# Layer norm before the hidden layer with one inverse root, x normalised on ScalarE, and another order of GpSimd's work

## The edit

The two inverse roots of the second branch become one: with variance v, the product of 1/sqrt(v + e) and 1/sqrt(v/(v + e) + e) is the inverse root of v(1 + e) + e². The normalised x of the next but one group comes from one ScalarE instruction for each tile, behind the mask's copies, in place of two GpSimd instructions. GpSimd's turn is now: mask, the last step of the ternary weights of the group before, bias, the first low half of the outputs, the low halves of x, the other low halves of the outputs, and the first four steps of the weights; it waits for `dve_mt` ahead of the mask and for `dve_x1` ahead of the weights.

```diff
-            def normalise(g):
-                pool.wait_ge(S["pe_q"], CC * g)
-                for t in range(GT):
...
-                    ch.link(nc.gpsimd.tensor_tensor(xn[:, t, :], src, r.broadcast_to([P, C]), ALU.mult))
-                    nc.gpsimd.tensor_tensor(xn[:, t, :], xn[:, t, :], m.broadcast_to([P, C]), ALU.add)\
-                        .then_inc(S["xn"], 1)
-            def mask_and_bias(g):
-                pool.wait_ge(S["pe_a"], 8 * g)
+            def mask_cast(g):
+                pool.wait_ge(S["dve_mt"], g)
                 nc.gpsimd.tensor_copy(mask_bv[:, :, 0:KEYS], mask_uv[:, bass.ds(GT * g, GT), :])\
                     .then_inc(S["pool_mask"], 1)
-                bias(g)
-            def ternary(g):
+            def ternary(g, last=False):
                 pool.wait_ge(S["ld_piece"], 32 * (g + 1))
+                if not last:
+                    pool.wait_ge(S["dve_x1"], GT * g + 2)
...
+            def ternary_end(g):
                 pool.wait_ge(S["pool_mid"], 4 * (g + 1))
                 nc.gpsimd.tensor_tensor(piece_q, piece_t[:, 0:2 * PIECE], piece_q, ALU.subtract)\
                     .then_inc(S["pool_tern"], 1)
@@ GpSimd's turn
-                mask_and_bias(g + 1)
+                mask_cast(g + 1)
+                if not first:
+                    ternary_end(g - 1)
+                bias(g + 1)
+                outputs_low(g, 0, 1)
                 transpose_low(g + 1)
-                outputs_low(g)
+                outputs_low(g, 1, CC)
...
-                if not last:
-                    normalise(g + 2)
                 ternary(g)
@@ ScalarE
+            def normalise(g):
+                for t in range(GT):
+                    src = xs[:, bass.ds(GT * g + t, 1), :].rearrange("p a c -> p (a c)")
+                    nc.scalar.activation(xn[:, t, :], src, ACT.Identity, scale=ln_r[:, bass.ds(GT * g + t, 1)],
+                                         bias=ln_nmr[:, bass.ds(GT * g + t, 1)]).then_inc(S["xn"], 1)
...
                     evacuate_q(g + 1, lambda: reciprocal(g, CC - 1))
+                    if first:
+                        act.wait_ge(S["dve_lnrest"], 2)
+                    if not late:
+                        normalise(g + 2)
...
             abs_sums()
+            act.wait_ge(S["dve_lnrest"], 1)
+            normalise(1)
             act.wait_ge(S["ld_wp"], 16)
@@ VectorE, h_stats
-                ch.link(ts(v_2nd[:, :], mvbv[:, :, 1], LN_EPS, None, ALU.add))
+                ch.link(ts(v_2nd[:, :], mvbv[:, :, 1], 1.0 + LN_EPS, LN_EPS * LN_EPS, ALU.mult, ALU.add))
                 rsqrt(ch, rboth, v_2nd, nt1, GT)
-                ch.link(tt(nt1[:, 0:GT], rboth[:, :], rboth[:, :], ALU.mult))
-                ch.link(tt(v_2nd[:, :], nt1[:, 0:GT], mvbv[:, :, 1], ALU.mult))
-                ch.link(ts(v_2nd[:, :], v_2nd[:, :], LN_EPS, None, ALU.add))
-                rsqrt(ch, r2nd, v_2nd, nt1, GT)
-                ch.link(tt(rboth[:, :], rboth[:, :], r2nd[:, :], ALU.mult))
```

More of the change, by code:

```diff
@@ L251, in build @@
         nt1 = sb("nt1", TILES)
-        r2nd = sb("r2nd", GT)
         rboth = sb("rboth", GT)
@@ L531, in transpose_low, with outputs_low @@
                         .then_inc(S["xn_low"], 1)
-            def outputs_low(g):
-                for c in range(CC):
+            def outputs_low(g, first, end):
+                for c in range(first, end):
                     pool.wait_ge(S["dve_aoh"], CC * g + c + 1)
@@ L561, in _ @@
             pool.wait_ge(S["pool_zero"], 5 + HPC)
-            pool.wait_ge(S["dve_lnrest"], 1)
-            normalise(1)
             pool.wait_ge(S["ld_bc"], 64)
@@ L567, in turn @@
             def turn(g, first=False, last=False):
-                mask_and_bias(g + 1)
+                mask_cast(g + 1)
[3 more added lines that the diff above has]
+                outputs_low(g, 0, 1)
                 transpose_low(g + 1)
-                outputs_low(g)
+                outputs_low(g, 1, CC)
                 if first:
                     pool.wait_ge(S["dve_half"], 1)
-                    pool.wait_ge(S["dve_lnrest"], 2)
                     pool.wait_ge(S["kst_in"], 16 * HPC * 3)
-                if not last:
-                    normalise(g + 2)
                 ternary(g)
@@ L582, in _ @@
             turn(GROUPS - 2, last=True)
-            outputs_low(GROUPS - 1)
-            ternary(GROUPS - 1)
+            pool.wait_ge(S["dve_mt"], GROUPS)
+            ternary_end(GROUPS - 2)
+            outputs_low(GROUPS - 1, 0, CC)
+            ternary(GROUPS - 1, last=True)
+            ternary_end(GROUPS - 1)
             for half in range(2):
@@ L723, in guess_count, with group @@
                     .then_inc(S["smp_cnt"], 1)
-            def group(g, first=False, last=False):
+            def group(g, first=False, late=False, last=False):
                 exp_chunk(g, 0)
@@ L779, in _ @@
             group(0, first=True)
-            with act.Fori(1, GROUPS - 1) as g:
+            with act.Fori(1, GROUPS - 2) as g:
                 group(g)
+            group(GROUPS - 2, late=True)
             group(GROUPS - 1, last=True)
@@ L1063, in h_stats, with h_values @@
                 ch.link(last)
-                ch.link(ts(v_2nd[:, :], mvbv[:, :, 1], LN_EPS, None, ALU.add))
+                ch.link(ts(v_2nd[:, :], mvbv[:, :, 1], 1.0 + LN_EPS, LN_EPS * LN_EPS, ALU.mult, ALU.add))
                 rsqrt(ch, rboth, v_2nd, nt1, GT)
-                ch.link(tt(nt1[:, 0:GT], rboth[:, :], rboth[:, :], ALU.mult))
-                ch.link(tt(v_2nd[:, :], nt1[:, 0:GT], mvbv[:, :, 1], ALU.mult))
-                ch.link(ts(v_2nd[:, :], v_2nd[:, :], LN_EPS, None, ALU.add))
-                rsqrt(ch, r2nd, v_2nd, nt1, GT)
-                ch.link(tt(rboth[:, :], rboth[:, :], r2nd[:, :], ALU.mult))
-            def h_tile(ch, g, t):
+            def h_values(ch, g, t):
                 v = xs[:, bass.ds(GT * g + t, 1), :].rearrange("p a c -> p (a c)")
@@ L1076, in h_tile, with h_eights @@
                 ch.link(stt(v, v, rboth[:, t:t + 1], b_bc[:, :], ALU.mult, ALU.add))
+            def h_eights(ch, g, t):
+                v = xs[:, bass.ds(GT * g + t, 1), :].rearrange("p a c -> p (a c)")
                 ch.link(ts(habs.bitcast(i32), v.bitcast(i32), 0x7FFFFFFF, None, ALU.bitwise_and))
@@ L1081, in h_tile @@
                 ch.link(last)
+            def h_tile(ch, g, t):
+                h_values(ch, g, t)
+                h_eights(ch, g, t)
             def h_group_end(g):
                 copy(cand1[:, bass.ds(GT * 32 * g, GT * 32)], eights[:, 0:GT * 32]).then_inc(S["dve_h"], 1)
-            PER = 49
+            PER = 35
             def turn(g, ch, first=False, last=False):
```

## What the kernel has to compute

```python
def _layernorm(x, axis=-1, eps=1e-05):
    m = jnp.mean(x, axis=axis, keepdims=True)
    v = jnp.var(x, axis=axis, keepdims=True)
    return (x - m) / jnp.sqrt(v + eps)

def _L0_ffn_ref(x, ln_g, ln_b, w1, w2):
    ...
    h = _layernorm(x, ln_g, ln_b)          # with its own mean, variance, rsqrt(var + 1e-05)
    h = _qlinear(h, w1)                    # 8-bit activations, ternary weights
    h = jax.nn.gelu(h, approximate=False)
    out = _qlinear(h, w2)
    return out
x = x + _L0_xattn_ref(_layernorm(x, axis=-1), ctx_1024, mask_BxSxS2_bk0, ...)
x = x + _L0_ffn_ref(_layernorm(x, axis=-1), L0_ffn_ln_g, L0_ffn_ln_b, L0_ffn_w1, L0_ffn_w2)
```

## Baseline

| what | us |
|---|---|
| median of 3 runs (lowest, highest) | 961.98 (961.73, 962.05) |
| the profiled execution's own time | 960.62 |
| its span | 958.6 |
| PE busy in the span | 804.0 (84%) |
| DVE busy | 791.8 (83%) |
| ACT busy | 555.7 (58%) |
| POOL busy | 322.7 (34%) |
| one steady group, 333.70 to 398.80 | 65.10 |
| of it busy: PE, DVE, ACT, POOL | 62.08, 55.77, 31.59, 40.83 |

### Profiler output for the unedited kernel

The page is one execution under the profiler, slowest core; times in us unless marked ns, Lnnn a source line. Parts: engine busy times, 40 slices in busy tenths (PEclk is TensorE's granted clock), DMA queues, the critical chain, the costliest instruction groups (busy, mean ns, idle before and its releaser), DMA issues.

```text
span 958.6 us, 15174 instructions
## 1 busy us (share of the span) xinstructions
PE 804.0 (84%) x4784; PEld 381.3 (40%) x4784; DVE 791.8 (83%) x1918; ACT 555.7 (58%) x729; POOL 322.7 (34%) x240
## 2 busy tenths in 40 slices
PE   6799979999999999999999971199999101999998
PEld 4453443443533534534435221044444000555554
DVE  7777688889887897898887668769999888788885
ACT  3957407445355275254543564167876666888884
POOL 0173483583872954936826161000000000000000
PEclk9899999999999999999999985589999655999999
DMA  9992210312113013103121115047671002569992
GB/s 293 346 370 59 50 46 16 101 45 76 39 45 101 17 43 116 45 26 89 45 90 25 46 66 221 21 176 299 275 285 61 0 1 101 196 229 358 363 365 101
DMA packets 54584, 125.75 MB, mean 131 GB/s; under 512 B 11870, under 2 KB 25054, under 8 KB 49298
## 3 DMA queue, kind: packets, MB, share of 16 engines
q1 hardware_dynamic: 49840, 110.20, 32.7%
q10 hardware_dynamic: 4705, 15.07, 4.1%
HBM read 69.58 MB, written 46.14 MB: 121 GB/s over the span
## 4 chain that ended last, share of the span: by engine, by line
PE 51%; DVE 36%; issue 7%; ACT 4%; SPq 1%; DMA 1%; DVEq 1%; ACTq 0%; POOL 0%; POOLq 0%
PE quad L1814 12%; DVE mid L1313 10%; PE quad L1587 6%; PE quad L1482 6%; DVE m_max L1028 5%; DVE piece L1341 4%; PE quad L1804 3%; PE quad L1561 3%; PE quad L1556 3%; PE quad L1565 3%; PE quad L1553 3%; PE quad L1513 2%; PE quad L1541 2%; PE quad L1518 2%; PE quad L1532 1%
## 5 line engine op out<-in xcount | busy, mean ns | idle before, releaser
L653 ACT ACTIVATE wmix<-quad 128x512 f32<-128x512 f32 x160 | 81.8, 609 | 148.7 <-PE quad L1541 148.7
L1814 PE MATMUL quad<-wmix,piece 128*128 128x512 bf16 x512 | 116.4, 381 | 0.0
L1754 PE MATMUL quad<-wmix,stage 128*128 128x512 bf16 x512 | 114.4, 385 | 1.3 <-ACT stage L809 1.3
L537 POOL TENSOR_TENSOR stage<-late,stage 128x512 f16<-128x512 f32 x32 | 45.8, 1432 | 157.4 <-DVE stage L1051 157.4
L1028 DVE TENSOR_REDUCE m_max<-quad 128x8 f32<-128x1240 f32 x64 | 90.2, 1448 | 6.3 <-PE quad L1518 6.2
L1482 PE MATMUL quad<-wmix,stage 128*128 128x512 f16 x384 | 91.1, 393 | 0.9 <-DVE m_max L1028 0.4
L1754 PEld LDWEIGHTS quad<-wmix,stage 128*128 (+1 forms) x512 | 50.5, 99 | 61.9 <-issue 4.8
L1587 PE MATMUL quad<-stage,wmix 128*128 128x512 f16 x336 | 75.0, 379 | 0.0
L1814 PEld LDWEIGHTS quad<-wmix,piece 128*128 128x128 bf16 x512 | 49.1, 98 | 53.7 <-issue 1.1
L883 ACT COPY piece<-quad 128x2048 bf16<-128x2048 bf16 x32 | 59.6, 1863 | 17.1 <-PE quad L1804 17.1
L1513 PE MATMUL quad<-mask_b,mats 128*128 128x310 bf16 x256 | 47.3, 308 | 17.8 <-DVE m_max L1028 7.4
(11 more groups left out here) (277 smaller groups left out, 1779.4 us busy)
## 6 DMA issues: line engine op xcount, KB each, us to landing
stage<-z_spill SPq DMA_DIRECT2D x24, 1024.0 KB, 7.6
z_spill<-qst SPq DMA_DIRECT2D x24, 512.0 KB, 2.8
z_spill<-piece SPq DMA_DIRECT2D x18, 512.0 KB, 2.6
xs<-in_w ACTq DMA_DIRECT2D x8, 1024.0 KB, 9.1
piece<-in_w SPq DMA_DIRECT2D x16, 512.0 KB, 4.4
x_spill<-xs SPq DMA_DIRECT2D x8, 1024.0 KB, 3.9
qst<-x_spill SPq DMA_DIRECT2D x32, 256.0 KB, 7.7
out<-qst SPq DMA_DIRECT2D x32, 256.0 KB, 7.4
```

Of the source, the lines that this page charges most:

```text
L653: nc.scalar.activation(PT[:, c % 2, i, :], bank[i], ACT.Exp, scale=SCALE)\
L1754: last = mm(dst[:, n * GW:(n + 1) * GW], hqT[:, k, bass.ds(P * t, P)], w1T[:, k, j:j + per_bank, :], start=k == 0, stop=k == CC - 1)
L1814: last = mm(bank[4 + k % 4], q2T[:, k % 2, j, :], w2T[:, j // JP, j % JP, :], start=j == 0, stop=j == JT - 1)
```

## A guess before measuring

PE, busy 62 of 65 us in a steady group, was taken as the bound, so other engines' savings count only where PE waits. 9.4 + 5.4 + 2.8 = 17.6 us gave 944.4 us, between 940.5 and 950.5.

## Measured

Run time went down by 1.5%.

| what | before | after |
|---|---|---|
| median, us | 961.86 (959.1 to 962.05) | 945.3 (941.96 to 946.52) |
| the profiled execution's own time | 960.62 | 941.96 |
| its span | 958.6 | 940.1 |
| busy: PE, DVE, ACT, POOL | 804.0, 791.8, 555.7, 322.7 | 799.2, 752.8, 575.8, 265.6 |
| first copy of mT to the eighth (seven turns) | 465.4 | 451.8 |

The ratio is 0.985, with a 95% interval of 0.9811 to 0.9889: 16.6 us less by the medians. The profiled execution was the fastest of its four, so its span shows 18.5 us.

A forecast was written before the change was run, and what follows sets the result against it.

The forecast's parts named there:

- PE waits 1.0 us for the close of the first chunk of heads: After `h_stats`: without fourteen instructions, 5.5 us, VectorE is ready before ScalarE's reciprocal and PE runs through, saving 1.0 us a group.
- The last tile of the turn runs beside GpSimd's normalise: Turn's end: last `h_tile` beside GpSimd's normalise, PE waits 0.7 us for the sums into x; moving it saves about 0.6 us.
- ScalarE's copies of the mask become the bound: Turn's end: with `normalise` on ScalarE and VectorE ahead, the mask's copies, ending at 382.11, limit the gain to about 0.6 us.
- In the second group a 4.1 us GpSimd instruction holds a small VectorE instruction: Second group: the weights' last step holds a VectorE copy 3.96 us, PE idles 3.63; waiting for `dve_mt` saves 5.4 us once.
- the usual 1.6 us of a turn: Two waits of PE, after `h_stats` and at the turn's end, together save 1.6 us in each of six groups.
- six groups put at 9.4 us: The saving of 1.6 us in each of six groups, entered in the sum as 9.4 us.
- The last statistics save 2.8 us: The last `h_stats` stands alone on the path; fourteen links of 0.20 us save 2.8 us.
- Low halves of x some 3 us later, with 7 us to spare: Low halves of x, now some 3 us later, still have 7 us before PE reads them.
- ScalarE's new instructions: ScalarE's new 2.6 us fall in an idle stretch of 18 us.
- The strongest way to slower: Moved 4.1 us step beside the statistics holds VectorE every group, 6 times 5.4 us, about 977 us; doubted, slower at 0.05.

## Afterwards

### Why the prediction was right, and where its account was not

The kernel became 16.6 us faster by the medians, 961.86 to 945.3 (ratio 0.985, 0.9811 to 0.9889); the prediction said 944.4 us, in a range of 940.5 to 950.5. The main cause is the order of GpSimd's work. Put alone into the kernel before, with two roots and the normalising left where they were, it brought the time to 950.2 us and took 11.7 of the 13.6 us that the seven turns of the attention lost. Moving the normalising to ScalarE took 1.8 us more in the turns (453.7 to 451.9 with two roots), and the single root 2.8 us behind the last group, where the fourteen small instructions of 0.20 us that it saves stood alone on the path. The 13.6 and the 2.8 us make 16.4 of the 16.6 us.

Point by point:

- *PE waits 1.0 us for the close of the first chunk of heads, which VectorE makes only behind its statistics, and the single root frees it.* The size held: with the root alone in the kernel before, a steady turn (one of the four in the middle that are alike) went from 65.1 to 63.9 us. The cause was incomplete. GpSimd's order alone gave the same 63.9, and with two roots put back into the changed kernel the turn stayed at 63.35. Either part is enough, and the two do not add. What makes the order enough is that GpSimd now makes the first low half of the outputs ahead of the low halves of x: it then waits for VectorE and is silent beside the second root. With the low halves of x first again, and two roots, four instructions took about 1.1 us in place of 0.2, PE waited 2.3 us and the kernel took 968.5 us in place of 948.1.
- *The last tile of the turn runs beside GpSimd's normalising, and without that about 0.6 us a turn are gained until ScalarE's copies of the mask become the bound.* The size held: with the normalising back on GpSimd the steady turn was 63.9 us and not 63.35. The new bound was another. VectorE's first maxima, which started 1.82 us behind PE's first unit of scores, now start 1.28 us behind it and wait for it, and PE's second unit starts without any wait, 0.19 us after the mask's copy had ended.
- *In the second group a 4.1 us GpSimd instruction holds a small VectorE instruction, for 5.4 us in all, beside the usual 1.6 us of a turn.* The 5.4 us came in full: the stretch from PE's matmuls to the next sum into x went from 11.37 to 6.01 us. What missed is the 1.6 us, since the turn behind the collision was counted among the six that save it. The two turns around the collision gave 3.7 and 1.9 us, 5.6 together, where 7.0 were counted, and the rest of the second turn even went from 61.50 to 61.72 us. There the collision had made VectorE's statistics run clear of GpSimd's bias, so that VectorE already waited 1.8 us for ScalarE and PE had no 1.0 us wait to give back; and the 0.42 us that PE waited at its end for the sum into x became 0.59 us of waiting for a transfer. The four steady turns gave 1.6 to 1.8 us each, a little over what was counted. In all the turns gave 13.6 us where 14.8 were counted, with six groups put at 9.4 us (six times the rounded 1.6 are 9.6).
- *The last statistics save 2.8 us.* It held: the stretch went from 8.60 to 5.83 us, and the changed kernel with two roots took 2.75 us more (948.05 to 945.3).
- *Low halves of x some 3 us later, with 7 us to spare.* They end at 343.67 and PE reads them at 348.6: 5 us to spare, still harmless. ScalarE's new instructions took 2.9 us a turn in place of the 2.6 counted, as harmless.
- *The strongest way to slower: the moved step holds a small VectorE instruction in every turn, about 977 us.* It did not happen at its new place, beside the sums and the statistics. It is what happens at the old place, directly behind the first four steps, in the new order: there the kernel took 978.1 us, a turn of 68.2 us.

Why a VectorE instruction of 0.2 us lasts as long as a GpSimd instruction beside it: in every such stretch shown here the small ones came to an end with GpSimd's, 3.96 us beside one of 4.11, 1.1 to 1.2 us beside ones of 1.1 to 1.3. The Trainium skill, "SBUF — State Buffer", section "SBUF: two separate sides", says that the pair of ports that the two share is an exclusive lock held for the whole instruction; it concerns VectorE instructions in a mode that uses both of its ports, and those with two SBUF inputs while GpSimd's reads SBUF. By that rule the trace agrees: instructions that read PSUM (the sums into x at 0.69 us, the maxima at 1.45) and the one-input statistics (2.47 us for four) kept their times beside GpSimd. A cast with one SBUF input was held too, for 4.1 us, with the weights' last step behind the first four; that fits the rule if it ran in a mode with both ports, which the trace does not name. The clock is told of below.

### What to carry to other kernels

Where VectorE and GpSimd work on SBUF at once, count the small VectorE instructions that fall beside large GpSimd ones, those that take their operands from SBUF: here each lasted as long as its neighbour, so an engine that is off the path can set the path by when it works. Order it by what the other engine does in that stretch: behind a wait for VectorE's own result, or beside work that reads PSUM. And when two parts of a change attack the same wait, test each alone, since their gains need not add: here 1.2 us a turn could be had by either. A gain that is read from a steady turn should also not be added to a turn that is already disturbed.

### What the runs showed of the hardware

A short wait of PE cost more than itself. In the changed kernel with two roots and with GpSimd's low halves of x first again, PE idled 2.3 us in the turn shown; in the 5.7 us from 352.3 on the granted clock was 0.70, between stretches at 1.00:

```profile
346.40:352.30 5.90, 3.48 (x28) 1.26 (x21) 5.52 (x9) 5.30 (x10) 4.50 (x4) 1.00 0.00 0
352.30:358.00 5.70, 5.66 (x20) 1.14 (x20) 5.37 (x12) 1.23 (x2) 1.60 (x1) 0.70 0.00 0
358.00:364.00 6.00, 6.00 (x37) 1.98 (x33) 5.79 (x12) 3.24 (x7) 1.59 (x1) 1.00 0.00 0
```

The stretch behind the same wait in the last turn, 2.2 us long, stayed at 1.00 (the third number from the end):

```profile
487.70:493.40 5.70, 5.70 (x27) 1.40 (x28) 5.39 (x12) 1.23 (x2) 1.60 (x1) 1.00 0.00 0
```

A mean of 0.70 there is a mix of the two levels, 1.2 and 2.4 GHz. Not every turn paid: of the six in that kernel that had the wait, two lasted 65.9 and 65.7 us, with 1.00 behind it, and four 67.5 to 67.9, with 0.70 behind it. In the kernel before, the wait of 3.63 us in the second group was followed by a granted clock of 0.68 for 5.3 us. In the kernel with the weights' last step behind the first four, each of seven waits of 3.0 to 3.2 us was followed by 0.66 for 5 us. The 1.0 us waits of a steady turn left it at 1.00. So a wait that grows from one to two or three microseconds can cost its length twice. Why two of the six waits of 2.2 to 2.3 us cost nothing more is not shown.
